# Image 1's loads behind the weights, stores on ScalarE's queue, kernel logits first

## The diff under test

Image 1's seven loads are issued directly behind the weights, with no waits between them. The stores, except the last chunk's, move from SyncE to ScalarE's queue, each placed one chunk later in ScalarE's order; SyncE then holds only the loads, each behind the store that frees its place. At the start the kernel logits are computed ahead of the channel logits, kdiag (the softmax weights on a diagonal) ahead of the sigmoids, and the norm bias and two block steps move back; two of the warming products go.

```diff
--- before.py
+++ after.py
@@ -208,8 +208,6 @@
         MERGED = [CHUNKS - 2, CHUNKS - 1]
         PLAIN = [f for f in range(LAST) if f not in MERGED]
 
-        LATE = 4
-
         def place(f):
 
             return PLAIN.index(f)
@@ -306,24 +304,12 @@
             sp.dma_start(pa[:, early_par:], par[:, early_par:]).then_inc(params_in, 16)
             for j in range(2 * CT):
                 sp.dma_start(w[:, j // 2, j % 2], wt[:, j // 2, j % 2]).then_inc(weight_in[j], 16)
-            load(CHUNKS)
-            sp.wait_ge(row_done, 3)
-            load(CHUNKS + 1)
-            for f, products in enumerate((1, 2, 4, 5, 7), CHUNKS + 2):
-
-                sp.wait_ge(mm_done, products)
+            for f in range(CHUNKS, RING):
                 load(f)
 
-            for f in range(LAST):
-                if f in MERGED:
-                    sp.wait_ge(merge_done, CT * (MERGED.index(f) + 1))
-                else:
-                    sp.wait_ge(add_done, CT * (place(f) + 1))
-                sp.dma_start(out_d[f // CHUNKS, :, :, pixels(f)], ring(f)).then_inc(chunk_out[f % RING], 16)
-                for done in [f - 1] * (1 <= f <= LATE) + [f] * (f >= LATE):
-                    if done + RING < TOTAL:
-                        sp.wait_ge(chunk_out[done % RING], 16)
-                        load(done + RING)
+            for f in range(TOTAL - RING):
+                sp.wait_ge(chunk_out[f], 16)
+                load(f + RING)
             for j, (t, first, end) in enumerate(TAIL):
 
                 sp.wait_ge(tail_done[j], 1)
@@ -366,6 +352,14 @@
                 nc.scalar.activation(y[:, place(f) % 2, t], acc[k % BANKS][:, 0:COLS], ACT.Identity, bias=obias[:, t:t + 1],
                                      scale=oscale[:, f // CHUNKS % 2, t:t + 1]).then_inc(evac_done, 1)
 
+            def store(f):
+
+                if f in MERGED:
+                    act.wait_ge(merge_done, CT * (MERGED.index(f) + 1))
+                else:
+                    act.wait_ge(add_done, CT * (place(f) + 1))
+                act.dma_start(out_d[f // CHUNKS, :, :, pixels(f)], ring(f)).then_inc(chunk_out[f % RING], 16)
+
             def guess(b):
 
                 act.wait_ge(var_ready, b + 1)
@@ -445,8 +439,8 @@
             absolute_sum(0)
             absolute_sum(1)
             absolute_sum(2)
-            channel_exponentials(1, CH)
             kernel_exponentials(0)
+            channel_exponentials(2, CH)
             absolute_sum(3)
             first_hi(0, 0)
             first_hi(0, 1)
@@ -464,7 +458,7 @@
             for t in range(CT):
                 norm(1, t)
             first_whi(3, whole)
-            channel_exponentials(2, FL)
+            channel_exponentials(3, FL)
             for t in range(CT):
                 norm(2, t)
             split(2)
@@ -488,11 +482,13 @@
                                              bias=obias[:, t:t + 1]).then_inc(tail_biased, 1)
                     if f >= 1 and f + NORM_AHEAD < TOTAL:
                         norm(f + NORM_AHEAD, t)
+                    if f >= 1 and t == 0:
+                        store(f - 1)
                     if b + 1 < B:
                         if (n, t) == at["guess"]:
                             guess(b + 1)
                         if (n, t) == at["exp"]:
-                            channel_exponentials(b + 3, slice(KERNELS, HEADS))
+                            channel_exponentials(b + 4, slice(KERNELS, HEADS))
                             kernel_exponentials(b + 1)
                         if (n, t) == at["mix"]:
                             first_mix(b + 1)
@@ -725,34 +721,34 @@
             pool_means(0)
             dve.wait_ge(bn_ready, 1)
             hidden_units(0)
-            logits(slice(KN.start, CH.stop))
+            logits(KN)
             kernel_max(0, 1)
+            logits(CH)
 
 
 
             block_top(0)
-            sigmoid_sums(CH, 1)
-            after()
-            sigmoids(CH)
             dve.wait_ge(ksum_ready, 1)
-            dve.wait_ge(weight_in[0], 16)
-            after()
-            norm_scale(0)
             dve.wait_ge(params_in, 16)
             nc.vector.tensor_tensor(kdiag[:, :, :], p_("ident").unsqueeze(1).to_broadcast([P, KERNELS, P]),
                                     ez[:, KN].unsqueeze(2).to_broadcast([P, KERNELS, P]),
                                     ALU.mult).then_inc(kdiag_ready, 1)
+            sigmoid_sums(CH, 1)
+            dve.wait_ge(weight_in[0], 16)
             step(first_mix(0, 0, front))
             after(1)
-            norm_bias(0)
-            after()
+            sigmoids(CH)
+            after(1)
             step(first_mix(0, 1, front))
-            block_unit(0)
+            after(1)
+            norm_scale(0)
             after(1)
             step(first_mix(0, 2, front))
             after(1)
+            norm_bias(0)
+            block_unit(0)
+            after()
             block_scale(0)
-            after()
             first_mix(0, 3, front).then_inc(first_mix_ready, 1)
 
             def block_weights_in(o):
@@ -767,14 +763,14 @@
 
             dve.wait_ge(weight_in[1], 16)
             step(first_mix(0, 0, rear))
+            after()
+            step(first_mix(0, 1, rear))
             block_top(1)
             after()
-            step(first_mix(0, 1, rear))
-            after()
             step(first_mix(0, 2, rear))
+            after()
+            first_mix(0, 3, rear).then_inc(first_mix_ready, 1)
             block_unit(1)
-            after(1)
-            first_mix(0, 3, rear).then_inc(first_mix_ready, 1)
             after()
             block_scale(1)
 
@@ -893,7 +889,7 @@
                         if (n, t) == at["logits"]:
                             hidden_units(b + 1)
                             logits(slice(0, HEADS))
-                            kernel_max(b + 1, b + 3)
+                            kernel_max(b + 1, b + 4)
                         if (n, t) in at["mix"]:
                             mix_kernel(b + 1, 1 + at["mix"].index((n, t)))
                         if (n, t) == at["split"]:
@@ -1066,7 +1062,7 @@
             pe.wait_ge(const_ready, 1)
             pe.wait_ge(params_in, 16)
             pe.wait_ge(means_ready, 1)
-            keep_awake(18)
+            keep_awake(16)
             hidden(0)
             block_row(0)
             keep_awake(12)
@@ -1078,7 +1074,7 @@
             for k in range(KERNELS):
                 ins = nc.tensor.matmul(mix_p[:, :].rearrange("p (h c) -> p h c", h=2), kdiag[:, k], w[:, 1, :, k],
                                        start=(k == 0), stop=(k == KERNELS - 1))
-                if k == 0:
+                if k == 1:
                     block_row(1)
                 if k == 2:
                     block_top(1)
```

More of the change, by code:

```diff
@@ L769, in _ @@
             step(first_mix(0, 0, rear))
+            after()
+            step(first_mix(0, 1, rear))
             block_top(1)
             after()
-            step(first_mix(0, 1, rear))
+            step(first_mix(0, 2, rear))
             after()
-            step(first_mix(0, 2, rear))
+            first_mix(0, 3, rear).then_inc(first_mix_ready, 1)
             block_unit(1)
-            after(1)
-            first_mix(0, 3, rear).then_inc(first_mix_ready, 1)
             after()
```

## What the kernel has to compute

```python
xg = _gn(x)                                   # group norm, 32 groups of 16 channels, no affine part
pooled = jnp.mean(xg, axis=(2, 3))
h = relu(((pooled @ fc_w.T) - abn_m) * (abn_g / sqrt(abn_v + EPS)) + abn_b)     # 32 hidden units
ch_att = sigmoid(h @ ch_w.T + ch_b)           # 512 input channels
fl_att = sigmoid(h @ fl_w.T + fl_b)           # 512 output channels
kn_att = softmax(h @ kn_w.T + kn_b)           # 4 kernels
agg_w = einsum('bk,koc->boc', kn_att, weight) # one mixed 512 x 512 weight per image
y = einsum('bchw,boc->bohw', xg * ch_att, agg_w) * fl_att
out = x + (y - bn_m) * (bn_g / sqrt(bn_v + EPS)) + bn_b
```

## The kernel as it stood

| what | before |
|---|---|
| median of three runs | 303.28 us |
| profiled execution, its own time | 306.27 us |
| its span, slowest core (core 3) | 304.5 us |
| spans of the 8 cores | 298.9 to 304.5 us |
| TensorE busy | 270.5 us (89%) |
| VectorE, ScalarE, GpSimd busy | 215.2, 222.9, 153.0 us |
| moved by DMA | 56.24 MB |

### Its profile

One profiled execution on the slowest core, in us unless ns is written; L12 is line 12 of the kernel. 1 busy time (PEld: TensorE's weight loads), 2 busy tenths in 40 slices (PEclk: granted clock), 3 DMA queues, 4 the chain that ended last, 5 costly groups with the idle time before them and its releaser, 6 DMA issues.

```text
span 304.5 us, 4004 instructions; the slowest of 8 cores (298.9 to 304.5 us)
## 1 busy us (share of the span) xinstructions
PE 270.5 (89%) x1422; PEld 140.6 (46%) x1422; DVE 215.2 (71%) x348; ACT 222.9 (73%) x311; POOL 153.0 (50%) x116
## 2 busy tenths in 40 slices
PE   0004999999999999995999999999999999999996
PEld 0003544555555555552455555555555555555554
DVE  2788798999889999758799869647798332222202
ACT  1002998999699978774695999778995998777740
POOL 0200000599472045564269687656399776565450
PEclk9999999999999999999899999999999999999999
DMA  7999927998946854766675677411312333333314
GB/s 173 314 322 331 327 105 178 300 342 249 371 134 163 237 156 171 214 180 175 202 226 214 210 253 229 156 64 58 123 40 80 123 121 121 123 122 121 123 68 174
DMA packets 29972, 56.24 MB, mean 185 GB/s; under 512 B 1280, under 2 KB 27392, under 8 KB 29952
## 3 DMA queue, kind: packets, MB, share of 16 engines
q1 hardware_dynamic: 29952, 55.99, 57.8%
HBM read 30.29 MB, written 25.69 MB: 184 GB/s over the span
## 4 chain that ended last, share of the span: by engine, by line
PE 80%; DMA 10%; DVE 4%; SPq 2%; issue 1%; ACT 1%; POOL 0%; DVEq 0%; ACTq 0%
PE product L1033 12%; PE product L1038 11%; PE product L1017 11%; PE product L1042 11%; PE product L1019 11%; PE product L1018 11%; DMA x_ring<-x 7%; DMA out<-x_ring 3%; SPq L303 2%; PE product L1058 2%; PE product L1063 2%; PE product L1053 2%; PE product L969 1%; PE product L1009 1%; PE product L1007 1%
## 5 line engine op out<-in xcount | busy, mean ns | idle before, releaser
L952 POOL TENSOR_TENSOR x_ring<-x_ring,y 128x448 f32<-128x448 f32 x100 | 149.8, 1517 | 117.9 <-ACT y L366 117.2
L366 ACT ACTIVATE y<-product,out_bias,out_scale 128x448 f32<-128x448 f32 x100 | 71.4, 719 | 28.3 <-PE product L1019 19.3
L715 DVE TENSOR_TENSOR x_lo<-x_norm,x_hi 128x1792 f16<-128x1792 f32 x27 | 61.3, 2271 | 43.4 <-ACT x_hi L357 43.4
L347 ACT ACTIVATE x_norm<-x_ring,norm_bias,norm_scale 128x448 f32<-128x448 f32 x108 | 80.5, 751 | 0.0
L1018 PE MATMUL product<-x_lo,w_hi 128*128 128x448 f16 x200 | 70.9, 355 | 0.0
L1019 PE MATMUL product<-x_hi,w_lo 128*128 128x448 f16 x200 | 70.9, 355 | 0.0
L1017 PE MATMUL product<-x_hi,w_hi 128*128 128x448 f16 x200 | 70.9, 355 | 0.0
L517 DVE BATCH_NORM_STATS2 chunk_stats<-x_ring 128x6 f32<-128x448 f32 x84 | 45.5, 609 | 5.0 <-DMA x_ring<-x 5.0
L357 ACT ACTIVATE x_hi<-x_norm 128x1792 f16<-128x1792 f32 x26 | 44.1, 1696 | 0.8
L1033 PE MATMUL product<-x_hi,w_hi 128*128 128x448 f16 x200 | 42.3, 355 | 0.0
L1042 PE MATMUL product<-x_lo,w_hi 128*128 128x448 f16 x200 | 41.9, 352 | 0.0
(11 more groups left out here) (119 smaller groups left out, 200.1 us busy)
## 6 DMA issues: line engine op xcount, KB each, us to landing
out<-x_ring SPq DMA_DIRECT2D x27, 896.0 KB, 4.6
x_ring<-x SPq DMA_DIRECT2D x21, 896.0 KB, 7.3
x_ring<-x SPq DMA_DIRECT2D x11, 448.0 KB, 10.5
weight<-wt SPq DMA_DIRECT2D x8, 512.0 KB, 16.0
x_ring<-x SPq DMA_DIRECT2D x6, 224.0 KB, 12.4
out<-x_ring SPq DMA_DIRECT2D x3, 224.0 KB, 2.0
params<-par SPq DMA_DIRECT2D x1, 326.0 KB, 14.0
out<-x_ring SPq DMA_DIRECT2D x2, 112.0 KB, 1.7
```

The lines of the kernel that those rows point to most:

```text
L347: ins = nc.scalar.activation(xn[:, f % 2, t], ring(f)[:, t], ACT.Identity, bias=nbias[:, b % 2, t:t + 1], scale=nscale[:, b % 2, t:t + 1])
L366: nc.scalar.activation(y[:, place(f) % 2, t], acc[k % BANKS][:, 0:COLS], ACT.Identity, bias=obias[:, t:t + 1], scale=oscale[:, f // CHUNKS ...
L715: nc.vector.tensor_tensor(lo_of(f), norm_of(f), hi_of(f), ALU.subtract).then_inc(lo_ready, 1)
L952: nc.gpsimd.tensor_tensor(ring(f)[:, t], ring(f)[:, t], y[:, place(f) % 2, t], ALU.add).then_inc(add_done, 1)
```

## A guess before measuring

TensorE (89% busy) was taken as the bound; with the 4.8 us wait gone, the slowest span falls from 304.5 to 300.0 to 300.5 us, plus 1.8 us, given as about 301.3 us; range 299.0 to 304.0.

## Timing with the edit

The edit cost 8.2% of the run time.

The changed kernel takes 329.16 us (median of six, 328.16 to 336.76) against 303.23 us before: a ratio of 1.0824, 95% interval 1.0769 to 1.0879. The profiled execution took 328.64 us, its span is 326.8 us. From the counts and ratios further down, single executions of 354 to 358 us are left out, in which all cores of one die had mean clocks of 0.83 to 0.91: 358.17 and 354.18 us of the kernel before, 357.15 and 356.04 us of two of the experiments.

The account below looks back on a forecast made before the run.

Parts of the forecast that it names:

- the step to the end: Whole span: core 3 from 304.5 to about 299.5 us, cores 4 and 5 at 301.0 and 298.9; new slowest 300.0 to 300.5.
- the wait amid chunk 10: TensorE on the slowest core: 4.8 us lost before chunk 11, behind a store and load on one queue; would disappear.
- The sum: Whole run: slowest span of 300.0 to 300.5 us plus the profiled run's 1.8 us, given as about 301.3 us.
- The other side: Start: image 1's loads compete with last weight loads, first products 3 to 4 us later, about 306.5 us; slower 0.10.

## Looking back

### Why the prediction was wrong

The forecast was 301.3 us, 0.7% faster; measured were 329.16 us, 8.2% slower.

- **What failed: the step to the end.** It took the cores without a loss of clock, 298.9 to 301.0 us, as the floor that the slowest core would come to, with the clock they had. In the profile the cores that kept the clock do stand at 300.4 to 302.2 us; but four of eight lost it, at 0.81 of full speed for some 159 us, and stand at 325.7 to 326.8 us. A chunk took 11.03 instead of 9.08 us.
- **Main cause: that loss of clock on pairs of cores.** It accounts for the time: 159 us of longer chunks come to about 26 us, and slowed and other cores differ by 25.7 us. Of the three parts of the change it is the stores on ScalarE's queue to which the runs tie such a loss. With the stores alone moved the kernel took 331.2 us against 304.5 us, and two pairs of cores lost the clock in every execution. With everything but the stores it took 303.4 us against 304.5 us, and none did. With the loads alone it took 305.6 us against 305.6 us. That the stores brought the loss in the runs of the change itself is not shown: there the traced fall came ahead of the first store, as said below.
- **What of the stores: the place of the first ones.** The first store stood in ScalarE's order ahead of the scaling of chunk 1 and waited for GpSimd, and ScalarE stood still with it for 3.12 us. The prediction treated a store on ScalarE's queue as one that only leaves sooner, and gave ScalarE no wait. With the first four stores a few steps later (and the loads metered) ScalarE does not stand still behind them, TensorE does not wait for image 1's hidden units (1.37 us otherwise), no pair lost the clock in nine executions, and the kernel takes 302.5 us against 304.5 us.
- **What held: the wait amid chunk 10.** The prediction put 4.8 us of the slowest core down to a store and a load on one queue: chunk 7's store at 121.09 us, and the load behind it at 131.00 us. TensorE waited 3.49 us there and then ran at half speed (0.50) for some 3.4 us. On the cores that kept the clock in the changed kernel this wait is gone. With the first stores placed later, core 3 issued that store at 118.08 us, 3 us earlier as forecast, and the load at 125.91 us, 5 us earlier where 8 were forecast; its cores lie within 298.3 to 299.9 us, and the ratio is 0.9952 (0.9923 to 0.9981), near the 0.9935 of the forecast. That is another kernel, and no confirmation of the forecast for this one. What removes the wait is the stores, not the loads: with loads and start alone the slowest core still waited 2.09 us there.
- **The sum did not close.** A span of 300.0 to 300.5 us and the 1.8 us by which a run's time stands above its span make 301.8 to 302.3 us, and not 301.3. Beside a loss of 26 us that changes nothing.
- **The other side was named wrongly.** It was to be image 1's loads delaying the first products by 3 to 4 us. In the profiles these began 0.1 to 1.0 us earlier on seven cores (on core 3 at 37.84 us, before at 38.85 us) and 1.5 us later on one, core 4, which was not among the slowed ones.

Two things stay open. First, why a standstill behind a store ends in a loss of clock. In the four other kernels that lost it, three with the whole change but the loads issued otherwise and one with the stores alone, the clock fell 4.2 to 5.6 us after TensorE took up again. It fell only on pairs whose two cores took up within 0.8 us of each other (each core's time counted from its own start), but two pairs as close kept it. A wait of 0.67 us on all cores, without the stores, brought no loss, and neither did one of 2.25 us on a single core; one of full length on all cores could not be judged.

Second, in the one trace of the whole change the clock fell at 45.8 us, some 16 us before the first store. In that execution no store can have brought it down, and the cores that waited 1.37 to 1.39 us near 85 us are those that kept the clock. It may be no single case. A core that is slowed early is spared the two waits of 1.7 us, and in three of the five executions in which some cores kept the clock the slowed ones stood 24.8 to 25.2 us above them, the traced one among them; in the four kernels with a fall near 90 us it was 26.3 to 28.4 us in every execution. This is an estimate from the cores' spans. Loads and new start together, without the stores, did not show such a fall in ten executions, though perhaps on another chip; and on one chip, whose eight cores are slowed with the kernel before too, the clock fell at 45.5 to 47 us with no part of the change in place. So the stores are shown to be enough for a loss of this size on one chip, and loads and start not to be; what set off the early fall stays open.

### What to carry to other kernels

A store issued from ScalarE's queue held up ScalarE here for 3.12 us, until what it stores was ready; place such a store behind work that is ready sooner, and look in the timeline for an engine that stands idle ahead of the instruction after the store. When eight cores run dense products, look at the span and granted clock of every core before explaining a time: a change of a few microseconds in one engine's order came with a loss of 26 us by the clock alone. And test the parts of a change one by one, on the chip of the result: the time at which the clock fell pointed at the loads, and the loads alone cost nothing.

### What the runs showed of the hardware

- The granted clock has a level between 1.2 and 2.4 GHz: 0.81 of full speed, products 0.23 instead of 0.19 us apart. The Trainium skill, TensorE: Matmul & The Clock Gate, Part 1, tells of a peak-current limiter that sets a whole die to 13/16 of full speed, 1.95 GHz, once three of its cores run dense products, and that holds it while the load lasts. The level agrees (0.81). The rest differs in the changed kernel: the loss came in pairs of cores, one pair of a die at 0.81 beside one at 1.00; the kernel before had mean clocks of 0.994 to 1.000 on all eight cores with TensorE 89% busy; and the clock rose again at 204.8 us while TensorE went on at 5.00 us of 5.00. On the chip where the kernel before took 340.1 us the four cores of a die did fall together, within 1.6 us.
- Both cores of a pair fell and rose together, and the loss had one length: in the whole change, cores 2, 3, 6 and 7 all fell between 45.4 and 46.0 us and rose between 204.0 and 205.0 us, after 159 us; with the stores alone, cores 0 and 1 fell at 89.3 to 89.5 us and cores 6 and 7 at 90.6 to 90.8, and rose after 161 and 160 us. So a mean clock of 0.91 does not tell when the clock fell.
- Chips differ: the kernel before took 303.2, 305.6, 304.5 and 340.1 us in the four groups of runs, and in the last all eight cores had mean clocks of 0.87 to 0.90.
